# Fewer, larger transfers for the key and query stacks, and waits already made left out

## The diff under test

The two scratch tensors of the keys become one, and one transfer writes a part of both halves (3 writes where there were 6). The late queries are read in three transfers of 24 rows each, for all heads (4 of all 72 rows and four heads before). The keys are read in four transfers, one for each half of the keys and each half of the heads (8 before). All reads stand together in the order, right behind the last write. The first late group thus waits for all three query reads and two key reads. Every engine keeps a record of the counts that it has waited for, and leaves out a wait that an earlier one covers; some waits have changed places.

```diff
 ORDER_TABLE = """
 ls 0, fx, ls 1, p1 0, lx 0, p1 1, wqs, xt 0 0, fill 7 7, lx 1, hr, xc 0 0, xt 1 1, kz1 2, xc 1 1, qproj 0 3, kz 0 2,
 qproj 1 4, q0c 3, kz 1 2, kproj 0 6, qpart 0 4, kproj 1 7, kza 6, qwrite 0, qrest 0 4, mx0 0 0 1 2 3, kpart 0 0 6,
-kpart 1 0 7, qpart 1 4, kwrite 1 0, krest 0 0 6, krest 1 0 7, mr0 0 0 1 2 3, qrest 1 4, qwrite 1, kpart 0 1 6,
-vproj 0 5, hw, kpart 1 1 7, kwrite 0 0, krest 0 1 6, qpart 2 4, krest 1 1 7, kwrite 1 1, vc 0 5, ctx 4, kpart 0 2 6,
-qwrite 2, np0 0, mx0 1 0 1 2 3, kpart 1 2 7, kwrite 0 1, k2c 4, kwrite 1 2, k2m, kwrite 0 2, nt0 0 5,
+kpart 1 0 7, qpart 1 4, krest 0 0 6, krest 1 0 7, mr0 0 0 1 2 3, qrest 1 4, qwrite 1, kpart 0 1 6,
+vproj 0 5, hw, kpart 1 1 7, kwrite 0, krest 0 1 6, qpart 2 4, krest 1 1 7, vc 0 5, ctx 4, kpart 0 2 6,
+qwrite 2, np0 0, mx0 1 0 1 2 3, kpart 1 2 7, kwrite 1, k2c 4, k2m, kwrite 2, qread 0, qread 1, qread 2, kread 0 0, kread 1 0, kread 0 1, kread 1 1, nt0 0 5,
 vproj 1 6, mr0 1 0 1 2 3, nc0 0 5, vc 1 6, sc0 0 4 5 6 7, np0 1, mx0 2 0 1 2 3, ex0 0 0 4 5, ex0 0 1 6 7,
-ca0 0 0, qread 0, nt0 1 5, mr0 2 0 1 2 3, nc0 1 5, ca0 0 1, kread 1 0, sc0 1 4 5 6 7, kread 0 0, np0 2,
-mx0 3 0 1 2 3, ex0 1 0 4 5, kread 1 1, ex0 1 1 6 7, kread 0 1, ca0 1 0, nt0 2 5, pv0 0 4, qread 1,
-mr0 3 0 1 2 3, ca0 1 1, nc0 2 5, kread 0 2, pv0 1 5, oc 0 4, kread 1 2, max 4 0 4, oc 1 5, sc0 2 0 1 2 3,
-mr_ 4 0 4, kread 1 3, np0 3, qread 2, ot 0 6, ex0 2 0 0 1, nt0 3 7, max 4 1 4, on 0 6, qread 3, mr_ 4 1 4,
-nc0 3 7, ca0 2 0, max 4 2 0, max 4 3 1, ex0 2 1 2 3, kread 0 3, mr_ 4 2 0, sc0 3 4 5 6 7, mr_ 4 3 1, ca0 2 1,
+ca0 0 0, nt0 1 5, mr0 2 0 1 2 3, nc0 1 5, ca0 0 1, sc0 1 4 5 6 7, np0 2,
+mx0 3 0 1 2 3, ex0 1 0 4 5, ex0 1 1 6 7, ca0 1 0, nt0 2 5, pv0 0 4, 
+mr0 3 0 1 2 3, ca0 1 1, nc0 2 5, pv0 1 5, oc 0 4, max 4 0 4, oc 1 5, sc0 2 0 1 2 3,
+mr_ 4 0 4, np0 3, ot 0 6, ex0 2 0 0 1, nt0 3 7, max 4 1 4, on 0 6, mr_ 4 1 4,
+nc0 3 7, ca0 2 0, max 4 2 0, max 4 3 1, ex0 2 1 2 3, mr_ 4 2 0, sc0 3 4 5 6 7, mr_ 4 3 1, ca0 2 1,
...
-        k_scr = [nc.dram_tensor(f"k_scr{b}", (PARTS, HD, H, W), BF16, kind="Internal").ap() for b in range(HALVES)]
+        k_scr = nc.dram_tensor("k_scr", (PARTS, HD, HALVES, H, W), BF16, kind="Internal").ap()
...
-        s_kscr = [sem(f"s_kscr{b}") for b in range(HALVES)]
+        s_kscr = sem("s_kscr")
         s_qscr = sem("s_qscr")
-        s_kstack = [[sem(f"s_kstack{b}_{g}") for g in range(NG)] for b in range(HALVES)]
-        s_qstack = [sem(f"s_qstack{g}") for g in range(NG)]
+        s_kstack = [sem(f"s_kstack{i}") for i in range(NG // 2)]
+        s_qstack = sem("s_qstack")
...
+        def waits_of():
+
+            seen = {}
+
+            def new(sem, count):
+                known = seen.get(id(sem), 0) >= count
+                seen[id(sem)] = max(count, seen.get(id(sem), 0))
+                return not known
+            return new
...
-            def write_k(b, p):
-                sp.wait_ge(s_kpart[b], p + 1)
-                sp.dma_start(k_scr[b][p].rearrange("d h s -> h d s"), kparts[:, p, columns(half_tiles(b))])\
-                    .then_inc(s_kscr[b], 16)
+            def write_k(p):
+                for b in range(HALVES):
+                    sp.wait_ge(s_kpart[b], p + 1)
+                sp.dma_start(k_scr[p].rearrange("d b h s -> h d b s"), kparts[:, p].rearrange("p (b s) -> p b s", b=HALVES))\
+                    .then_inc(s_kscr, 16)
 
             def write_q(r):
                 sp.wait_ge(s_qpart, r + 1)
                 sp.dma_start(q_scr[:, r].rearrange("d h s -> h d s"), qparts[:, r]).then_inc(s_qscr, 16)
 
-            def read_k(b, g):
-
-                sp.wait_ge(s_kscr[b], 16 * PARTS)
-                heads = slice(G * g, G * g + G)
-                src = k_scr[b].rearrange("p d h s -> (p d) h s")[:, heads].rearrange("a h s -> a (h s)")
-                src = src.unsqueeze(1).to_broadcast([PARTS * HD, PARTS, G * W])
-                sp.dma_start(Ks[TOP:SLOPES, b, heads].rearrange("p h s -> p (h s)"), src).then_inc(s_kstack[b][g], 16)
-
-            def read_q(g):
-
-                sp.wait_ge(s_qscr, 16 * PARTS)
-                heads = slice(G * g, G * g + G)
-                src = q_scr.rearrange("d r h s -> (d r) h s")[:, heads].rearrange("a h s -> a (h s)")
-                src = src.unsqueeze(0).to_broadcast([PARTS, HD * PARTS, G * W])
-                sp.dma_start(Qs[TOP:SLOPES, heads].rearrange("p h s -> p (h s)"), src).then_inc(s_qstack[g], 16)
+            def read_k(b, i):
+
+                if b == 0 and i == 0:
+                    sp.wait_ge(s_kscr, 16 * PARTS)
+                heads = slice(H // 2 * i, H // 2 * (i + 1))
+                src = k_scr.rearrange("p d b h s -> (p d) b h s")[:, b, heads].rearrange("a h s -> a (h s)")
+                src = src.unsqueeze(1).to_broadcast([PARTS * HD, PARTS, H // 2 * W])
+                sp.dma_start(Ks[TOP:SLOPES, b, heads].rearrange("p h s -> p (h s)"), src).then_inc(s_kstack[i], 16)
+
+            def read_q(i):
+
+                if i == 0:
+                    sp.wait_ge(s_qscr, 16 * PARTS)
+                at = TOP + HD * PARTS * i
+                sp.dma_start(Qs[at:at + HD * PARTS].rearrange("p h s -> p (h s)"), q_scr.rearrange("d r h s -> (d r) (h s)"))\
+                    .then_inc(s_qstack, 16)
 
...
                 if k in held:
-                    pe.wait_ge(*held.pop(k))
+                    freed, n = held.pop(k)
+                    if new(freed, n):
+                        pe.wait_ge(freed, n)
...
                 h, t = G * (n % NG) + i, late_tile(n)
+                to = take(k, s_mxfree, max_count(n) + i + 1)
                 if i == 0:
-                    pe.wait_ge(s_mask, 1)
-                    pe.wait_ge(s_identb, 1)
-                    pe.wait_ge(s_qfixed, 32)
-                    pe.wait_ge(s_kfixed, 48)
-                    pe.wait_ge(s_qstack[n % NG], 16)
-                    for half in range(HALVES):
-                        pe.wait_ge(s_kstack[half][n % NG], 16)
-                to = take(k, s_mxfree, max_count(n) + i + 1)
+                    if new(s_kstack[n % NG // 2], 16 * HALVES):
+                        pe.wait_ge(s_kstack[n % NG // 2], 16 * HALVES)
+                    if new(s_qstack, 16 * PARTS):
+                        pe.wait_ge(s_qstack, 16 * PARTS)
+                    if new(s_qfixed, 32):
+                        pe.wait_ge(s_qfixed, 32)
+                    if new(s_kfixed, 48):
+                        pe.wait_ge(s_kfixed, 48)
+                    if new(s_mask, 1):
+                        pe.wait_ge(s_mask, 1)
+                    if new(s_identb, 1):
+                        pe.wait_ge(s_identb, 1)
                 q = Qs[0:USED, h, (t - TH) * P:(t - TH + 1) * P]
                 k_of = Ks[0:USED, :, h]
```

More of the change, by code:

```diff
@@ L600, in _ @@
             act.dma_start(ctxw_sb[:], ctxw).then_inc(s_ctxw, 16)
-            act.wait_ge(s_idle, 1)
+            if new(s_idle, 1):
+                act.wait_ge(s_idle, 1)
             act.activation(first_exp[:], idle[:, 0:1], ACT.Exp)
             def copy_xnT(b, k):
-                act.wait_ge(s_xnTp, b + 1)
+                if new(s_xnTp, b + 1):
+                    act.wait_ge(s_xnTp, b + 1)
                 act.copy(xnT[:, columns(half_tiles(b))], ps[k][:, 0:W]).then_inc(s_xnT, 1)
             def first_queries(k):
-                act.wait_ge(s_q0p, 1)
+                if new(s_q0p, 1):
+                    act.wait_ge(s_q0p, 1)
                 act.copy(q0T[:], ps[k][:, 0:W]).then_inc(s_q0T, 1)
             def later_keys(k):
-                act.wait_ge(s_kpp[0], 1)
-                act.wait_ge(s_headmask, 1)
+                if new(s_kpp[0], 1):
+                    act.wait_ge(s_kpp[0], 1)
+                if new(s_headmask, 1):
+                    act.wait_ge(s_headmask, 1)
                 for j in range(G // 2, G):
@@ L620, in key_part @@
             def key_part(b, p, k):
-                act.wait_ge(s_kpp[b], p + 1)
+                if new(s_kpp[b], p + 1):
+                    act.wait_ge(s_kpp[b], p + 1)
                 act.copy(kparts[:, p, columns(half_tiles(b))], ps[k][:, 0:W]).then_inc(s_kpart[b], 1)
             def query_part(p, k):
-                act.wait_ge(s_qp, p + 1)
+                if new(s_qp, p + 1):
+                    act.wait_ge(s_qp, p + 1)
                 act.copy(qparts[:, p], ps[k][:, 0:W]).then_inc(s_qpart, 1)
             def first_copy_negmax(n, k):
-                act.wait_ge(s_nm0Tp, n + 1)
+                if new(s_nm0Tp, n + 1):
+                    act.wait_ge(s_nm0Tp, n + 1)
                 if n >= 2:
-                    act.wait_ge(s_st0, n - 1)
+                    if new(s_st0, n - 1):
+                        act.wait_ge(s_st0, n - 1)
                 act.copy(nmT0[n % 2][:], ps[k].bitcast(BF16)[:, 0:W]).then_inc(s_nm0T, 1)
             def first_exponents(n, p, k0, k1):
-                act.wait_ge(s_st0, n + 1)
+                if new(s_st0, n + 1):
+                    act.wait_ge(s_st0, n + 1)
```

(147 more changed lines are left out.)

172 lines of the change are left out of this document (114 added, 58 removed).

## The computation

```python
scores = jnp.einsum('bhqd,bhkd->bhqk', q, k) * scale
scores = scores - slopes * rel
causal_mask = pos[None, :] > pos[:, None]
scores = jnp.where(causal_mask, jnp.finfo(scores.dtype).min, scores)
weights = jax.nn.softmax(scores, axis=-1)
out = jnp.einsum('bhqk,bhkd->bhqd', weights, v)
```

## Baseline

| | |
|---|---|
| time, median of 3 runs | 116.53 us (114.7, 116.53, 116.84) |
| span of the profiled execution, slowest core (2) | 115.6 us |
| spans of all cores | 111.7 to 115.6 us |
| PE, PEld, DVE, ACT, POOL busy | 89%, 69%, 64%, 53%, 33% |
| chain that ended last | PE 70%, SPq 10%, DMA 7%, DVE 4%, issue 4%, ACT 3% |
| TensorE busy, 14 to 26 us, 26 to 31 us, 31 to 34.5 us | 9.67 of 12, 4.21 of 5, 2.11 of 3.5 us |
| TensorE busy, 37 to 42 us, 42 to 50 us | 5.00 of 5, 7.94 of 8 us |
| DMA share and rate, 26 to 31 us | 0.57, 148 GB/s |
| the same, 31 to 34.5 us | 0.28, 93 GB/s |
| the same, 34.5 to 37 us | 1.00, 262 GB/s |
| Ks<-k_scr, Qs<-q_scr | 8 and 4 transfers of 144 KB |
| k_scr<-kparts, q_scr<-qparts | 6 and 3 transfers of 64 KB, landing 2.1 and 3.0 us after issue |

### Its profile

How to read it: one execution, slowest core, us unless ns; L and a number is a source line. 1 busy time by engine, 2 the same in 40 slices (tenths; PEclk the granted TensorE clock), 3 DMA queues, 4 the chain that set the end, 5 groups by cost and what they waited for, 6 DMA issues and landing times.

```text
span 115.6 us, 3588 instructions; the slowest of 8 cores (111.7 to 115.6 us)
## 1 busy us (share of the span) xinstructions
PE 103.3 (89%) x1376; PEld 79.6 (69%) x1376; DVE 74.4 (64%) x235; ACT 61.8 (53%) x138; POOL 38.5 (33%) x77
## 2 busy tenths in 40 slices
PE   5999987698578999999999979999996799999891
PEld 4787766476446775567665748866874689988890
DVE  5973535746675999989897623176157687078841
ACT  0517734454743796789975676785553146232230
POOL 6963061340590492924340191300021490000000
PEclk9999999999999999999999999999999955899999
DMA  2636522376339846196460000000000000000000
GB/s 68 160 73 171 95 71 69 73 166 150 128 105 264 288 118 186 24 166 231 132 187 0 6 0 6 0 0 6 0 9 3 0 0 0 6 0 0 0 0 23
DMA packets 5844, 8.61 MB, mean 74 GB/s; under 512 B 1193, under 2 KB 3673, under 8 KB 5817
## 3 DMA queue, kind: packets, MB, share of 16 engines
q0 software_dynamic: 1360, 4.48, 13.8%
q1 hardware_dynamic: 4018, 3.56, 12.5%
q10 hardware_dynamic: 450, 0.35, 1.3%
HBM read 7.60 MB, written 0.66 MB: 71 GB/s over the span
## 4 chain that ended last, share of the span: by engine, by line
PE 70%; SPq 10%; DMA 7%; DVE 4%; issue 4%; ACT 3%; POOL 0%; DVEq 0%
PE bank L1353 8%; DMA Qs<-q_scr 7%; PE bank L1188 7%; PE bank L1001 6%; PE bank L1170 6%; PE bank L997 6%; PE bank L1361 6%; SPq L461 5%; PE bank L1259 5%; PE bank L1149 4%; PE bank L1275 4%; PE bank L1237 3%; SPq L448 3%; PE bank L1294 2%; SPq L469 1%
## 5 line engine op out<-in xcount | busy, mean ns | idle before, releaser
L830 DVE TENSOR_REDUCE nmax<-bank 128x1 f32<-128x384 f32 (+1 forms) x32 | 19.0, 618 | 3.7 <-PE bank L1154 3.5
L665 ACT ACTIVATE prob<-bank 128x512 f32<-128x512 f32 x28 | 16.4, 596 | 5.0 <-PE bank L1170 4.6
L815 DVE TENSOR_REDUCE nmax<-bank 128x4 f32<-128x1024 f32 (+1 forms) x8 | 7.3, 953 | 8.0 <-PE bank L1071 8.0
L560 POOL TENSOR_TENSOR rstd<-veps,neghalf 128x2 f32<-128x2 f32 (+1 forms) x8 | 5.5, 690 | 20.2 <-DVE veps L769 20.1
L555 POOL TENSOR_SCALAR_AFFINE_SELECT prob<-prob 128x512 f32<-128x512 f32 x8 | 5.1, 639 | 17.1 <-ACT prob L665 17.0
L1353 PE MATMUL bank<-xownT,mw_sb 128*128 128x128 f32 x64 | 10.8, 333 | 0.0
L703 ACT ACTIVATE prob<-bank 77x512 f32<-77x512 f32 x16 | 8.7, 593 | 3.4 <-PE bank L1263 3.4
L1170 PE MATMUL bank<-Qs,Ks 83*128 83x128 bf16 x112 | 10.5, 220 | 0.0
L1353 PEld LDWEIGHTS bank<-xownT,mw_sb 128*128 128x128 f32 x64 | 10.1, 245 | 0.2 <-ACT hidden L749 0.2
L1170 PEld LDWEIGHTS bank<-Qs,Ks 83*128 83x128 bf16 x112 | 7.3, 98 | 2.9 <-issue 1.0
L1188 PE MATMUL bank<-prob,Vs 128*32 128x128 f32 x224 | 9.2, 279 | 0.0
(11 more groups left out here) (171 smaller groups left out, 229.6 us busy)
## 6 DMA issues: line engine op xcount, KB each, us to landing
mw_sb<-in_mw POOLq DMA_DIRECT2D x8, 512.0 KB, 5.8
Ks<-k_scr SPq DMA_DIRECT2D x8, 144.0 KB
Qs<-q_scr SPq DMA_DIRECT2D x4, 144.0 KB
late_sb<-in_late SPq DMA_DIRECT2D x1, 390.0 KB, 4.3
k_scr<-kparts SPq DMA_DIRECT2D x6, 64.0 KB, 2.1
x_sb<-in_x SPq DMA_DIRECT2D x2, 128.0 KB, 2.9
before_sb<-in_before POOLq DMA_DIRECT2D x1, 256.0 KB, 3.6
q_scr<-qparts SPq DMA_DIRECT2D x3, 64.0 KB, 3.0
```

The costliest lines, as they stand in the source:

```text
L665: act.activation(prob[n % PRB][:, i * S:(i + 1) * S], ps[k][:], ACT.Exp).then_inc(s_exp, 1)
L815: ins = dve.tensor_reduce(nmax0[n % 2][:, lt], four[:, :, cols], AX.X, ALU.max, negate=True)
L830: dve.tensor_reduce(nmax[n - NG][:, i:i + 1], ps[k][:, 0:key_blocks(n) * P], AX.X, ALU.max, negate=True)\
```

## On the chip

The edit saved 3.1% of the run time.

The changed kernel took 112.91 us (median of 6 runs, 111.84 to 115.92) beside 116.26 us before (6 runs): ratio 0.969, 95% interval 0.963 to 0.974. A second comparison on another chip gave 0.976 (0.968 to 0.984), 113.47 us. So it is faster by 3.4 us in the first comparison; 1.4 us was forecast. The ratios leave out runs in which a die had a lowered clock or that took over 1.5% longer than the fastest.

The account below looks back on a forecast made before the run. The prediction took TensorE to be nearly full from the late scores on, with most of SyncE's issuing hidden. It summed 116.5 - 1.2 (stop and issue) - 0.4 (waits) + 0.2 (larger first reads) = 115.1 us, range 112.9 to 117.0.

Parts of the forecast that it names:

- SyncE's row of issues: SyncE's queue before the late heads: three key writes and five reads fewer, some 5.8 us of issuing, last stack well before 34 us.
- the first late group's data: Before the first late scores: 1.15 MB needed instead of 0.43 MB, there near 25 us, just ahead of TensorE at 26.5 us.
- TensorE stood still for this transfer for 1.1 us only: At the late scores: this 1.1 us stop goes, with up to 0.46 us of issue behind it; 0 to 1.6 us in all.
- a price of 0.2 us: At the first late group: cost of needing all queries and half the keys, likely 0 to 0.5 us, 0.2 in the sum.
- left-out waits, credited 0.4 us: Waits left out act mostly behind matmuls; of the 4% issue in the chain, 0.4 us was credited.
- The clock: Slowest core's clock also sets the end; a changed rhythm alone can move the result by 2 us either way.
- The other side: Transfers share engines with expert weights at 148 GB/s: 1.15 MB take 7.8 us, first late scores wait 2 us, time 117.5 us.

## Afterwards

### Why the prediction was right in direction and less than half in size

In short, on core 5 (us; the first late score is the start of the first matmul that needs the stacks, and the block ends with the start of the last of the 16 matmuls of the first late groups; the last column is the median core's gain in the runs compared, against the kernel before on the same chip):

| kernel | first late score | block ends | first expert matmul | median span of cores | gain, same chip |
|---|---|---|---|---|---|
| before | 26.5 | 39.7 | 93.6 | 112.85 | |
| waits moved and left out, old transfers | 26.7 | 39.7 | 92.8 | 112.2 | 1.3 |
| new transfers alone | 26.3 | 37.6 | 91.4 | 111.85 | 1.3 |
| new transfers, waits moved | 25.5 | 36.8 | 91.0 | 111.1 | 1.8 |
| the whole change | 26.0 | 36.9 | 90.0 | 109.7 | 3.4 |
| the whole change, first keys in smaller reads | 25.0 | 36.0 | 89.1 | 108.6 | 4.5 |

**The main cause.** The new transfers bring the late stacks in time, and TensorE no longer stops for them. With them alone the kernel took 0.984 of the time (0.975 to 0.992), 1.9 us less. The moved and left-out waits bring the rest: 2.1 us more on the median core. With the old transfers they didn't show in the kernel's time (0.9997, 0.989 to 1.010), though the median core gained 1.3 us. The whole change took 0.969, and 0.976 on a second chip.

**How the transfers did it.** TensorE's stops ended with the query stacks. Before, the third query stack's last count came at 34.4 us on core 5, 2.5 us after that group's keys, and on each of the eight cores TensorE took its first score 0.45 to 0.46 us after that count. SyncE had issued that read at 26.9 us; the other 7.5 us are the transfer, of which the last went three packets at a time. With the new transfers alone SyncE issued its last read at 21.2 us and not at 28.5 us, and all query rows, read in another shape, were there at 22.5 us. How much the earlier issue brings without the new shape, no run tells.

**Direction: right; mechanism: in part.** The prediction named SyncE's row of issues as what delays the stacks and foresaw their end well before 34 us, which came. It didn't see that most of a query read's delay lay behind its issue. It put the first late group's data near 25 us; they were there at 25.0 to 26.1 us, and TensorE started the first late score at 25.1 to 26.1 us on the eight cores of the changed kernel.

**The first mis-sized term: "TensorE stood still for this transfer for 1.1 us only".** It read one row, the one with the DMA's name, and only for the slowest core (2). The waits of that core's matmul unit before (us in total, times, longest), 20 to 50 us, have two stops:

```profile
PE bank L1152 <- ACT prob L639: 1.3, 2, 1.1
PE bank L1152 <- DMA Qs<-q_scr: 1.1, 1, 1.1
```

The longest of the first row, 1.1 us, ended at 31.7 us, 0.45 us after the second query stack's last count, and core 5 has both stops under the DMA's name:

```profile
PE bank L1152 <- DMA Qs<-q_scr: 2.2, 2, 1.4
PEld bank L1152 <- issue: 3.0, 3, 1.6
```

The last row is mostly the weight load's idle time in the same two stops, and isn't to be added. So the stops were 2.3 us on core 2 and 2.2 us on core 5, where the prediction's net for this term was 1.0 us (1.2 us less a price of 0.2 us). With the transfers alone those cores' blocks ended 2.3 and 2.1 us earlier, and the kernel was 1.6% faster, 1.9 us of 116.7 us.

**The second, mis-sized more: left-out waits, credited 0.4 us, "mostly behind matmuls".** Added to the new transfers and the moved waits, leaving them out took 1.4 us off the median core in the profiles (111.1 to 109.7 us). Part of that is a clock fall near 90 us which fewer cores had (four of eight with all waits made, one after); on core 5 TensorE came 0.9 us sooner to the step that picks the core's own tokens (86.9 us, and 87.8 us with all waits made), ahead of any such fall. With them left out on TensorE only, the median was 109.8 us, but the kernel's time was 0.993 of that before, with one core at half clock for 6.8 us. So on the median core it is TensorE's waits that count. They are not all hidden. A row for it stood in the profile before. This is the weight load of the first-half maxima on core 5, before:

```profile
PEld bank L1063 <- issue: 2.0, 4, 0.7
```

And after:

```profile
PEld bank L1146 <- issue: 0.3, 1, 0.3
```

Its step begins with seven semaphores, five of them waited for already from the second time on. With the waits moved but all made the row already fell to 0.4 us, and 1.0 us then stood under VectorE's name; what leaving out brings shows in TensorE's busy time. By 24 us TensorE had done 0.98 us more work, of which moving the waits (and the new transfers) gave 0.13 us. Core 5's first two stretches before (stretch, us, busy and instructions of PE, PEld, DVE, ACT, POOL, clock, DMA share, GB/s):

```profile
0.00:24.00 24.00, 20.21 (x225) 15.68 (x229) 14.11 (x37) 10.72 (x26) 11.02 (x31) 1.00 0.44 98
24.00:38.00 14.00, 11.45 (x190) 8.33 (x181) 9.29 (x26) 6.83 (x14) 5.23 (x9) 1.00 0.60 169
```

And after:

```profile
0.00:24.00 24.00, 21.19 (x249) 16.67 (x252) 14.59 (x38) 11.33 (x27) 12.18 (x32) 1.00 0.56 129
24.00:38.00 14.00, 12.71 (x208) 9.46 (x200) 11.30 (x33) 8.19 (x16) 5.96 (x10) 1.00 0.49 130
```

With the new transfers and moved waits, all made, the sum of the two was 33.90 us (20.34 and 13.56 us), and after the whole change 33.90 us (21.19 and 12.71 us): by 38 us nothing is left of what leaving out had won, and its 0.9 us at the own tokens were won behind that.

**What tied the two.** On core 5 the early gain is worth nothing while the stacks are late: with the old transfers TensorE came sooner and waited longer, and the block ended at 39.7 us either way. On core 3 it ended 1.7 us sooner (36.5 us, 38.2 before), so that is not so on every core. With the new transfers the early gain is swallowed by the first stack, which now needs 1.15 MB. The prediction priced this at 0 to 0.5 us, for TensorE arriving at 26.5 us, when it was done with the step ahead at 24.9 us and stood 1.1 to 1.3 us. It did not follow its own left-out waits to that point. With the first keys in smaller reads the stop was gone and the median core took another 1.1 us less.

**The clock.** The prediction allowed 2 us either way for it. The slowest core of the profiles went from 115.6 us at 0.970 to 110.0 us at 0.984, 2.5 us more than the median core gained, so the profile flatters the change. In the other direction, a stop for the first stack was followed by half clock from 28 us on, for 3.4 to 6.8 us, on one core each in three of the profiles, while other cores with like stops kept theirs.

**The other side.** The case of a slower kernel, with transfers at 148 GB/s and 117.5 us, did not come: from 20 to 26 us the changed kernel's core 3 moved 203 GB/s. Its own terms (2 us of waiting, less 0.4 us for the waits) make 118.1 us and not 117.5.

Not tried: which of the three parts of the new transfers (one write for both halves, queries by rows, keys by half the heads) brings how much, and what the old reads would take if they were issued earlier.

### What to carry to other kernels

When an engine waits for many small transfers, add up the issuing time of the queue that starts them and look for the pause that it doesn't have; then look at when each transfer lands, as one of 144 KB here took 0.7 us to issue and 7.5 us more to land. Merge what is needed late, and keep small what is needed first. Price a wait by all idle time of the matmul unit ahead of the line that needs the data, under whatever name, counted once, and on more than the slowest core. A wait that an earlier wait covers costs its engine time at the head of a step, and what taking it out wins can be lost again where another wait ends last behind it.

### What the runs showed of the hardware

- **Issuing a transfer takes the same time at either size.** On SyncE a key read of 72 rows took 0.75 to 0.87 us to issue at 144 KB and at 288 KB alike (core 3; up to 1.18 us on core 5 before), a query read of 24 rows 0.34 to 0.42 us (core 5 after). On core 5 the twelve reads took 10.35 us (18.16 to 28.51 us), the seven 4.6 us. The Trainium skill, "DMA: Bandwidth & Descriptors", section "Issuing engines are not separate DMA queues", says that the time to initiate a DMA "is usually small relative to the DMA itself". For one read the trace agrees: 0.7 us of issue and 7.5 us more to the landing of the third query read.
- **A read can go through few DMA engines, by the trace.** An old query read of 144 KB raised its semaphore in 4 recorded steps and ran three packets of 2 KB at a time at its end (84 ns each, 36 per us, DMA share 0.26 from 31.5 to 34 us on core 5). The new one, with 24 rows outermost, raised it in 13, and the new reads ran twelve at a time (74% of the 16 engines from 20 to 25 us).
- **A wait already met takes TensorE about 0.1 us.** In the records of its semaphore instructions each lasts 0.051 us and follows the last by 0.10 to 0.11 us, as in the four at 22.67, 22.78, 22.88 and 22.99 us on core 3 before. There were 198 on core 2 before and 56 after. The Trainium skill, "Perfetto Trace Analysis", section "Per-engine timelines", has the sequencer take up the next instruction only when such a one is through; these records agree with it. With the met waits moved and left out, and the old transfers, TensorE took its first score 0.13 to 0.14 us after the third query stack's last count (seven cores) and not 0.45 us.
- **A core can lose more to the clock than to the stop ahead of it.** With waits left out on TensorE alone, core 3's TensorE was busy 1.11 us of 3.2 us, and then had 0.51 of its clock for 7 us, the lower level of 1.2 GHz for nearly all of it. The 3.4 us lost there are more than the 1.1 us by which smaller first reads shortened the median core. Other cores with stops nearly as long kept their clock, so the link is seen and not shown.
